# Two-layer graph network on one core: who makes the low halves of four weight units in the first attention layer

## The diff under test

In the third turn of each head (tile 2), behind its other work of the turn, VectorE now makes the low half of the unit whose high half ScalarE made in the second turn. GpSimd makes the low halves of the two units before these, then waits until the four are made, and goes on with the last two units of `Wr1`. In the first head VectorE first waits until GpSimd is through with the second unit, so that `unit_ready` counts in order.

```diff
@@ GpSimd @@
             lows(U_MIX1 + 2, 6)
-            lows(U_XL[0], 2 * GHEADS)
+            lows(U_XL[0], 2)
+
+            pool.wait_ge(unit_ready, U_SKIP[0] + 2)
+            lows(U_SKIP[0] + 2, 2)
             lows(U_XL[1], 2)
             after_phase(pool, 6)
             expert_rows(1)
@@ VectorE, gat(0), loop over heads and tiles @@
                         xl_chunk(h + 1, 0, t)
                         if t == FULL:
                             diagonal(h + 1)
+                    if h < heads and t == 2:
+                        if h == 0:
+                            vec.wait_ge(unit_ready, U_XL[0] + 2)
+                        unit_lo(U_XL[0] + 2 + h)
```

## What the kernel has to compute

```python
def gat_conv(x, edge_index, W, a_src, a_dst, bias, heads, out_ch, concat):
    ...
    xl = (x @ W).reshape(n, heads, out_ch)
    alpha_src = jnp.einsum('nhc,hc->nh', xl, a_src)
    alpha_dst = jnp.einsum('nhc,hc->nh', xl, a_dst)
    e = jax.nn.leaky_relu(alpha_src[src] + alpha_dst[dst], 0.2)
    m = jax.ops.segment_max(e, dst, num_segments=n)
    e = jnp.exp(e - m[dst])
    s = jax.ops.segment_sum(e, dst, num_segments=n)
    alpha = e / (s[dst] + 1e-16)
    msg = xl[src] * alpha[:, :, None]
    out = jax.ops.segment_sum(msg, dst, num_segments=n)
    ...
h0 = x
h = gat_conv(x, edge_index, W1, a_src1, a_dst1, b1, HEADS, HID, True)
h = layer_norm(h, g1, be1)
h = jax.nn.relu(h)
h = h + (h0 @ Wr1 + br1)
h1 = h
h = gat_conv(h, edge_index, W2, a_src2, a_dst2, b2, 1, OUT_DIM, False)
h = layer_norm(h, g2, be2)
h = h + (h1 @ Wr2 + br2)
```

## The kernel as it stood

| | |
|---|---|
| time, median of 3 | 2353.89 us (2353.49 to 2356.43) |
| the profiled execution: its time, its span | 2351.82 us, 2350.1 us |
| busy share of the span | PE 90%, PEld 86%, DVE 61%, ACT 39%, POOL 18% |
| 1600 to 1700 us, most of it in the heads: busy | PE 86.0, DVE 88.8, ACT 52.1, POOL 11.9 us |
| the 16 DMA engines in that stretch | 14% busy |

### Its profile

One profiled execution on the slowest core, in us unless ns is written; L12 is line 12 of the kernel. 1 busy time (PEld: TensorE's weight loads), 2 busy tenths in 40 slices (PEclk: granted clock), 3 DMA queues, 4 the chain that ended last, 5 costly groups with the idle time before them and its releaser, 6 DMA issues. The chain is left out here.

```text
span 2350.1 us, 32233 instructions
## 1 busy us (share of the span) xinstructions
PE 2107.1 (90%) x12766; PEld 2026.4 (86%) x12766; DVE 1430.8 (61%) x2271; ACT 920.3 (39%) x1216; POOL 427.7 (18%) x224
## 2 busy tenths in 40 slices
PE   6999999999999999999789859688878968999994
PEld 5898999998999999999669759588778947999994
DVE  7654556555762234323569763549874676888884
ACT  2342255555431111211147522125422225777772
POOL 1674200001103444333010033111120020000001
PEclk9999999999999999999879979899989978999997
DMA  6222233333331111110189832010122037999995
GB/s 219 42 49 65 94 129 115 115 115 145 118 125 31 51 61 41 61 41 1 55 283 346 274 142 81 27 45 28 64 78 71 1 145 280 366 367 378 370 369 176
DMA packets 158239, 326.89 MB, mean 139 GB/s; under 512 B 14376, under 2 KB 99336, under 8 KB 158090
## 3 DMA queue, kind: packets, MB, share of 16 engines
q1 hardware_dynamic: 133354, 265.66, 32.3%
q10 hardware_dynamic: 18976, 43.31, 5.1%
q0 software_dynamic: 5760, 15.86, 2.2%
HBM read 278.22 MB, written 46.49 MB: 138 GB/s over the span
## 5 line engine op out<-in xcount | busy, mean ns | idle before, releaser
L651 PE MATMUL banks<-weight_hi,xt_hi 128*128 128x384 f32 (+2 forms) x2208 | 740.8, 335 | 60.3 <-DVE xt_lo L1423 14.3
L654 PE MATMUL banks<-weight_lo,xt_hi 128*128 128x384 f32 (+2 forms) x2208 | 725.7, 329 | 0.0
L655 PE MATMUL banks<-weight_hi,xt_lo 128*128 128x384 f32 (+2 forms) x2208 | 724.6, 328 | 0.0
L651 PEld LDWEIGHTS banks<-weight_hi,xt_hi 128*128 128x128 f32 x2208 | 425.4, 193 | 71.7 <-issue 24.6
L654 PEld LDWEIGHTS banks<-weight_lo,xt_hi 128*128 128x128 f32 x2208 | 425.6, 193 | 0.4 <-issue 0.2
L655 PEld LDWEIGHTS banks<-weight_hi,xt_lo 128*128 128x128 f32 x2208 | 424.9, 192 | 0.0
L1888 DVE TENSOR_TENSOR weight_lo<-weight_raw,weight_hi 128x2304 fp32r<-128x2304 f32 (+2 forms) x153 | 341.1, 2242 | 53.7 <-ACT weight_hi L1156 53.2
L1156 ACT ACTIVATE weight_hi<-weight_raw 128x2304 fp32r<-128x2304 f32 (+2 forms) x153 | 286.7, 1882 | 96.2 <-PE banks L651 47.9
L854 POOL TENSOR_TENSOR weight_hi<-weight_raw,columns 128x2304 fp32r<-128x2304 f32 x20 | 80.5, 4027 | 690.1 <-DMA weight_raw<-L_gnn_root_in 322.6
L1651 DVE TENSOR_TENSOR held_lo<-banks,held_hi 128x384 fp32r<-128x384 f32 x80 | 44.6, 558 | 213.0 <-ACT held_hi L1083 213.0
L2469 PE MATMUL banks<-held_hi,a_rel 128*128 128x384 f32 (+1 forms) x550 | 171.5, 340 | 2.8 <-ACT a_rel L1098 2.8
(11 more groups left out here) (400 smaller groups left out, 3559.4 us busy)
## 6 DMA issues: line engine op xcount, KB each, us to landing
weight_raw<-L_ffn_w_in SPq DMA_DIRECT2D x102, 1152.0 KB, 7.5
weight_raw<-L_gnn_W_in SPq DMA_DIRECT2D x32, 1152.0 KB, 5.5
weight_raw<-L_ffn_W_in SPq DMA_DIRECT2D x17, 1152.0 KB, 10.0
products<-bias_rows SPq DMA_DIRECT2D x80, 192.0 KB, 1.9
slot_in<-slot_rows ACTq DMA_DIRECT2D x34, 384.0 KB, 5.9
slot_out<-bias_rows ACTq DMA_DIRECT2D x34, 384.0 KB, 6.8
weight_raw<-L_ffn_W_in SPq DMA_DIRECT2D x17, 576.0 KB, 9.1
product_back<-products SPq DMA_DIRECT2D x10, 960.0 KB, 4.7
```

What stands on the lines that cost most here:

```text
L651: ins = pe.matmul(dst, s[0], m[0], start=start, stop=False)
L654: pe.matmul(dst, s[0], m[1], start=False, stop=False)
L655: return pe.matmul(dst, s[1], m[0], start=False, stop=stop)
```

## On the chip

About level: a run takes 0.31% less time than it did.

The kernel after takes 2347.42 us (median of 15 runs, 2343.01 to 2358.22), before 2353.89 us (median of 15, 2351.47 to 2364.6): 0.9969 of before, with a 95% interval of 0.9959 to 0.9978. It is 0.3% faster, 6.5 us by the medians. Timed a second time, before took 2354.69 us (29 runs) and after 2349.96 us (12 runs), 4.7 us less.

What follows compares the result with a forecast made beforehand. The prediction took VectorE to bound the four attention heads, with TensorE close behind. Adding 6.9 us of subtractions and removing 13.1 us of delay gave -6.2 us, from 2353.9 to 2347.7 us, range 2344.5 to 2351.5 us.

Steps and rivals of the forecast that it cites:

- VectorE sets the pace: In the four attention heads VectorE has no gap, 4.46 us a tile; TensorE waits 18.0 us for its weights.
- 13.1 us removed: Twenty VectorE multiplies by the edge counts take 29.5 us, not 16.4; moving four units off GpSimd saves 3.3 us a head.
- 6.9 us added: Four subtractions of 1536 columns added to VectorE in the heads, estimated at 1.72 us each.
- No new wait: High half ready about 2.5 us before VectorE's turn in the heads; neither TensorE nor the next load held up.
- The stages behind move forward whole: Stages after the last head hang on it, so the whole -6.2 us reaches the end: 2353.9 becomes 2347.7 us.
- The rival that fell: In the heads, nearly full TensorE hides the long multiplies; VectorE's queue grows 6.9 us, giving 2360.8 us; slower given 0.04.

## Review

### Why the prediction was right, and where it was short

**The main cause.** In each of the four heads GpSimd's subtraction, which reads SBUF and took 3.7 to 4.1 us, kept a VectorE multiply of two SBUF operands from completing until about 0.7 us after GpSimd was done: 4.1 us instead of 0.82, 3.3 us lost a head (3.0 in the last). VectorE paces these heads, so the delay went straight to the end. The change takes GpSimd's reads out of the heads and pays with 1.75 us of VectorE a head. With the change kept and an unused GpSimd subtraction of the same size put back beside each head, one multiply a head took 4.1 us again and the kernel 2364.7 us, 1.0038 of before and 14.7 us more than the changed kernel timed beside it. With GpSimd writing zeros there for 4.27 us instead, all multiplies took 0.82 us and the kernel 2350.6 us, beside 2350.0 us for the changed kernel.

The rule behind this stands in the Trainium skill, page "SBUF — State Buffer", section "Who interferes with whom": a VectorE instruction with two inputs in SBUF contends with a GpSimd instruction that reads SBUF, not with one that only writes it. The runs agree, with 4.1 us beside the GpSimd that reads and writes and 0.82 us beside the one that only writes. No run had GpSimd read without writing.

**VectorE sets the pace.** The prediction took this from instructions without gaps, 4.46 us a tile, and from TensorE's waits for VectorE. It holds: with the four low halves left out altogether the steps in which they had stood fell from 6.13 to 4.47 us, and the kernel took 2340.7 us, about 9 us less than the changed kernel timed beside it (medians; the stretch of the twenty multiplies accounts for 6.4 of them, the rest isn't explained).

**13.1 us removed.** The forecast read this as 29.5 us of busy time of the multiplies less 20 x 0.82 us. A GpSimd subtraction put back into the changed kernel lengthened the four steps concerned by 3.24, 3.32, 3.31 and 3.26 us, 13.1 together. Before the change itself these steps took 29.92 us, against 17.07 in a kernel in which neither engine makes the four low halves: 12.85 us, since the last head lost only 3.0.

**6.9 us added.** This was estimated as four times 1.72 us, from 2.29 us for 2048 columns; each subtraction took 1.752 us. Its price in the steps was 1.67 us in three heads and 1.4 in the last, 6.4 us in all: the next instruction began 0.08 us before the subtraction ended (1651.24 against 1651.32 in the third head), and in the last head the step without a subtraction is 3.68 us instead of the 3.44 around it, so a little slack was there. So the sum of the steps is 6.43 - 12.85 = -6.42 us (29.92 to 23.50), where -6.2 was forecast. Both terms were forecast a little too large, which cancels in part.

**No new wait.** The forecast had the high half ready about 2.5 us before VectorE's turn. It was 2.15, 2.48, 2.49 and 1.19 us, less in the last head but never late; VectorE had no idle time before its subtractions and TensorE none for them.

**What was missing: the clock.** The prediction reckoned at one speed of TensorE. The stretch of the twenty multiplies shrank by 8.1 us, 1.7 more than its four steps. At the stall of the first head TensorE stood idle for 5.1 us before; after, its longest idle time at this place is 3.5 us. In both the granted clock was low behind it. The first row below is the end of the 5.1 us. Of the next two, one is before, 8 us behind the first head's stall, and one is after, 6 us from about the same place on (columns: stretch, length, PE, PEld, DVE, ACT and POOL busy, granted clock, DMA share, GB/s):

```profile
1593.41 0.87 PE L2716 MATMUL banks<-ident,att_p 128*128 128x128 f32 x3 [5.11 <-DVE attT_lo L2096]
```

```profile
1592.00:1600.00 8.00, 6.58 (x34) 6.62 (x35) 7.86 (x26) 2.64 (x5) 0.00 (x0) 0.57 0.28 96
1599.00:1605.00 6.00, 5.96 (x38) 5.99 (x38) 5.90 (x17) 2.75 (x5) 0.00 (x0) 0.72 0.40 132
```

Between the two levels, 1.2 and 2.4 GHz, a mean of 0.57 puts some 6.9 of the 8 us at the lower one, 0.72 some 3.4 of the 6. Over the whole stretch the mean clock follows the stalls: 0.87 with GpSimd's subtraction added to the changed kernel, 0.90 before (0.93 in its second profile), 0.96 after, 1.00 without any of the four low halves. At the same count of matmuls TensorE was busy 82.7, 80.8 (77.8), 75.9 and 72.7 us. In the second profile of before the steps outside the four were again 1.4 us longer in sum than after, though not the same ones, and so they were, by 1.4 us, with GpSimd's subtraction put back. In the four profiles without stalls their sum was the same within 0.02 us. Each longer step had a granted clock below 1 in itself or in the step before it (0.86 us more behind a step at 0.53, 0.79 behind one at 0.55, 0.67 in one at 0.78), but other steps at 0.64 to 0.74 cost nothing. That they were longer because of the clock is inferred from these rows, not shown: no run set the clock by itself, and the two profiles of before, with 0.90 and 0.93, differ by only 0.3 us in the length of the stretch.

**The stages behind move forward whole.** They do: the last stage, the experts of the second layer, took 454.4 and 455.2 us in the two profiles of before and 454.0 in one of after (460.9 in the other, and 454.0 in the kernel with GpSimd's zeros). But from the first low half of the second layer to the end of attention the change is worth 7.3 us in one pair of profiles and 8.8 in the other, yet 6.5 us by the medians, and 4.7 us when both kernels were timed a second time. The stage ahead, the experts of the first layer, was 1.3 to 6.6 us longer in the profiles with changed programs than in before's; whether that is chance is open. The forecast of 2347.7 us lies nearer to the 2347.4 measured than its terms deserve, and that is in part luck: it left out 1.7 us of gain in the heads and whatever the stage ahead costs, and the second timing gave 2350.0 us for the same kernel.

**The rival that fell.** Had a nearly full TensorE hidden the long multiplies, removing them would have gained nothing and the added work would have made it 2360.8 us. It took 2347.4. TensorE's weight loads waited 18.0 us for the multiplies before and wait 9.8 us after; those waits were the sign that nothing was hidden.

### What to carry to other kernels

When one instruction of a group takes several times its median, look at what GpSimd did in the same microseconds: here minimum 0.818, median 0.821 and maximum 4.125 us on one line, each long one ending about 0.7 us behind a GpSimd subtraction. Work on an engine with free time isn't free if it holds off the engine that sets the pace: here moving it onto the pacing engine won, because 1.75 us of own work replaced 3.3 us of standing still. A reason such as "GpSimd's company costs VectorE time" is cheap to test: put unused work of the same size back, once with reads and once with writes only.

### What the runs showed of the hardware that was not expected

- GpSimd's writes to SBUF cost VectorE nothing (4.27 us of memset, multiply at 0.82 us), its subtraction, which also reads, costs about the whole of its remaining length. VectorE work with an operand in PSUM wasn't held in the one place where it began beside such a subtraction: there the addition from the banks (L2224) took 0.42 us, as all twenty of that line, and the next instruction, with both operands in SBUF, 2.97 us instead of 0.42, ending 0.27 us behind GpSimd:

```profile
1728.90 3.52 POOL L946 TENSOR_TENSOR weight_lo<-weight_raw,weight_hi 128x1536 fp32r<-128x1536 f32 x1 [20.56 <-ACT weight_hi L983]
1729.38 0.42 DVE L2224 TENSOR_TENSOR wide_rows<-wide_rows,banks 128x256 f32<-128x256 f32 x1 [1.40 <-PE banks L655]
1729.72 2.97 DVE L2221 SCALAR_TENSOR_TENSOR wide_rows<-wide_rows,a_row 128x256 f32<-128x256 f32 x1
```

- The stall works both ways. In the third head of before VectorE's own pass over two SBUF operands began 0.1 us ahead of GpSimd and kept its 0.82 us; GpSimd's subtraction then took 4.10 us, against 3.47 us for the same size when VectorE was idle:

```profile
1557.37 3.47 POOL L946 TENSOR_TENSOR weight_lo<-weight_raw,weight_hi 128x1536 fp32r<-128x1536 f32 x1 [14.04 <-ACT weight_hi L983]
...
1643.93 0.82 DVE L2081 CUSTOM_DVE_ANT_0 att_logit<-att_logit,absent 128x640 f32<-128x640 f32 x1
```

  In the first, second and fourth head it took 3.67, 4.06 and 3.74 us, and that pass still had 0.4, 0.7 and 0.4 us to run when GpSimd began (0.7 in the third).
- Stalls of the pacing engine may cost twice: once in themselves and, if the longer steps do come from TensorE's lower clock behind them, once more, here 1.4 to 1.7 us in the stretch. The rows above fit this, but no run shows it by itself.
